# A seven-product feed-forward with a fourth product bank, another order of its work, and its units written out

### Which function is being tuned?

```python
vals = NVFP4_LUT[idx]                     # two 4-bit codes per byte
vals = vals.reshape(N, K // 32, 32) * scales[:, :, None]
...
gate = jnp.einsum('th,nh->tn', xt, Wg)
up = jnp.einsum('th,nh->tn', xt, Wu)
gelu = jnp.tanh(0.7978845608028654 * (gate + 0.044715 * gate ** 3)) * gate * 0.5 + gate * 0.5
inter = gelu * up
out = jnp.einsum('tn,hn->th', inter, Wd)
...
x = x + _L0_ffn_ref(_layernorm(x, axis=-1), ...)
```

### What does the change do?

In all units but the first, p5 goes to a fourth bank (pT, which served the transposes of the first unit), and the first half of the down projection moves ahead of p2. VectorE decodes the next unit at other places in the pair, and ScalarE's and VectorE's split of the second hidden half moves to the next pair. Codes and scales come in three transfers of a third each in place of one. The statistics of token blocks 2 and 3 move to the start of the first unit, and the normalised tokens get a second buffer. The loop is gone: all 16 units are written out.

```diff
 class Decoder:
...
-        self.s_load, self.s_w32 = sem("unit_loaded"), sem("weights32_ready")
+        self.s_load = [sem(f"third_loaded_{c}") for c in range(THIRDS)]
+        self.s_w32 = sem("weights32_ready")
...
     def load(self, sp, g):
 
-        sp.wait_ge(self.s_w32, g * THIRDS + W320)
         unit = bass.ds(g, 1)
-        sp.dma_start(self.codes[:].rearrange("p c n -> p (c n)"),
-                     self.packed[unit].rearrange("a p c n -> p (a c n)")).then_inc(self.s_load, 16)
-        sp.dma_start(self.scale[:].rearrange("p c n -> p (c n)"),
-                     self.scales[unit].rearrange("a k c n -> k (a c n)").unsqueeze(1).to_broadcast([KS, P // KS, THIRDS * D])
-                     ).then_inc(self.s_load, 16)
+        for c in range(THIRDS):
+            sp.wait_ge(self.s_w32, (g - 1) * THIRDS + c + 1 + W320)
+            sp.dma_start(self.codes[:, c], self.packed[unit, :, c].rearrange("a p n -> p (a n)")).then_inc(self.s_load[c], 16)
+            sp.dma_start(self.scale[:, c], self.scales[unit, :, c].rearrange("a k n -> k (a n)").unsqueeze(1).to_broadcast(
+                [KS, P // KS, D])).then_inc(self.s_load[c], 16)
...
     def bits(self, dve, g, c):
-        if c == 0:
-            dve.wait_ge(self.s_load, (g + 1) * 32)
+        dve.wait_ge(self.s_load[c], (g + 1) * 32)
...
# feed_forward
+        xn = [norm.xn, sb("ff_xn_odd", [P, norm.QUARTER, D], F32)]
...
-        DECODED_AT = {0: 0, 2: 1, 3: DOWN}
-
-        def over_groups(engine, body):
-
-            body(0, 0, True, False)
-            with engine.Fori(0, (GROUPS - 2) // 2) as i:
-                for r in (1, 0):
-                    body(i * 2 + (2 - r), r, False, False)
-            body(GROUPS - 1, 1, False, True)
+        def over_groups(body):
+
+            for g in range(GROUPS):
+                body(g, g % 2, g == 0, g == GROUPS - 1)
...
# decoded_hi, the down third
                 if not first:
-                    act.wait_ge(s_d1, (g - 1) * (TB * BT))
+                    act.wait_ge(s_d1, ((g - 1) * TB + 1) * BT)
...
# GpSimd
                 def x_sums(q):
 
                     pool.wait_ge(norm.s_xn, BT * (q + 1))
-                    b12 = norm.xn[:, 2:4, 0:H]
...
+                    past(pool, s_tr, XOPS * q)
+                    b12 = xn[q % 2][:, 2:4, 0:H]
...
                     if first:
                         x_sums(0)
-                        x_sums(1)
                         for q in range(2, TB):
                             norm.reciprocals(pool, q)
+                        for q in range(1, TB):
                             x_sums(q)
...
# TensorE, one pair
                     ahead = first and 0 < tb < TB - 1
+                    p5_bank, p5_free, p4_free = (pB, (s_c11, p + 1), (s_v, p + 1)) if first else (pT, (s_v, p), (s_c11, p + 1))
...
                     product(g, r, tb, first, pC, S2, T2, s_p6)
                     if start:
                         transposes(0, T4)
-                    else:
+                    if ahead:
+                        prepare(0)
+                    before(0, (0, 1, 2, 3))
+                    if not start:
                         pe.wait_ge(s_c21, p)
                     if ahead:
-                        prepare(0)
+                        prepare(1)
                     product(g, r, tb, first, pB, A12, B21, s_p2)
                     if ahead:
-                        prepare(1)
-                    before(0, (0, 1, 2, 3))
-                    if ahead:
                         prepare(2)
-                    pe.wait_ge(s_c11, p + 1)
-                    product(g, r, tb, first, pB, S1, T1, s_p5)
+                    pe.wait_ge(*p5_free)
+                    product(g, r, tb, first, p5_bank, S1, T1, s_p5)
...
-                    pe.wait_ge(s_v, p + 1)
+                    before(1, (2, 3))
+                    pe.wait_ge(*p4_free)
                     product(g, r, tb, first, pB, A22, T4, s_p4)
...
# ScalarE, one pair
                     nc.scalar.activation(q1[:], pA[:], ACT.Copy).then_inc(s_q1, 1)
+                    if not start:
+                        if not first or tb > 2:
+                            act.wait_ge(s_d1, (p - 2) * BT)
+                        hidden_high(p - 1, tb + 1, 1)
...
+                    if not first and tb == 0:
+                        decoded_hi(act, g, r, DOWN, False)
+                    if not first and not last and tb in (1, 3):
+                        decoded_hi(act, g + 1, 1 - r, tb // 2, False)
                     act.wait_ge(s_c12, p + 1)
                     gelu(p, 0)
...
-                    if not first and not last and tb in DECODED_AT:
-                        decoded_hi(act, g + 1, 1 - r, DECODED_AT[tb], False)
+                    if first and tb < 2:
+                        normed_block(tb + 2)
...
                     act.wait_ge(s_c21, p + 1)
                     gelu(p, 1)
...
-                    if not first or tb > 1:
-                        act.wait_ge(s_d1, (p - 1) * BT)
-                    hidden_high(p, tb, 1)
-                    if first and tb + 2 < TB:
-                        normed_block(tb + 2)
...
# VectorE, one pair
+                    if start:
+                        for q in range(2, TB):
+                            moments(q, written)
+                        for q in range(2, TB):
+                            norm.shifts(dve, q)
                     dve.wait_ge(s_q1, p + 1)
                     dve.wait_ge(s_p6, p + 1)
                     sum_of(u2[:], pC, q1[:], s_u2)
...
                         hidden_low(p - 1, tb + 1, 1)
-                    dve.wait_ge(s_p2, p + 1)
-                    sum_of(c_block(0, 0), pB, q1[:], s_c11)
...
-                    if steady:
-                        if tb == 0:
-                            bits(written, h, 0)
-                            values(written)
-                            weights.scaled(rh, 0)
-                        elif tb == 1:
-                            decoded_lo(dve, h, rh, 0)
-                            bits(written, h, 1)
-                            values(written)
-                        elif tb == 2:
-                            weights.scaled(rh, 1)
-                            bits(written, h, DOWN)
-                            values(written)
-                        else:
-                            weights.scaled(rh, DOWN)
-                            decoded_lo(dve, h, rh, 1)
+                    if steady and tb == 0:
+                        bits(written, h, 0)
+                    if not first and tb == 0:
+                        decoded_lo(dve, g, r, DOWN)
+                    if steady and tb == 1:
+                        bits(written, h, 1)
+                        values(written)
+                    if steady and tb == 2:
+                        weights.scaled(rh, 1)
+                        bits(written, h, DOWN)
+                    if steady and tb == 3:
+                        decoded_lo(dve, h, rh, 1)
+                    dve.wait_ge(s_p2, p + 1)
+                    sum_of(c_block(0, 0), pB, q1[:], s_c11)
...
-                    sum_of(v[:], pB, u2[:], s_v)
+                    sum_of(v[:], pB if first else pT, u2[:], s_v)
...
                     sum_of(c_block(0, 1), pA, v[:], s_c12)
...
+                    if steady and tb == 0:
+                        values(written)
+                        weights.scaled(rh, 0)
+                    if steady and tb == 1:
+                        decoded_lo(dve, h, rh, 0)
+                    if steady and tb == 3:
+                        values(written)
+                        weights.scaled(rh, DOWN)
                     hidden(p, 0)
...
-                    if steady and tb == 3:
-                        decoded_lo(dve, h, rh, DOWN)
                     add_previous(0, 1)
...
-                    if first and tb < 2:
-                        moments(tb + 2, written)
-                        norm.shifts(dve, tb + 2)
```

More of the change, by code:

```diff
@@ L943, in shifts, with normed @@
                                             op0=ALU.mult, op1=ALU.mult).then_inc(self.s_shift, 1)
-    def normed(self, X, n):
-        self.nc.scalar.activation(self.xn[:, n % self.QUARTER, :], X[:, n, :], ACT.Identity,
+    def normed(self, X, n, to=None):
+        to = self.xn if to is None else to
+        self.nc.scalar.activation(to[:, n % self.QUARTER, :], X[:, n, :], ACT.Identity,
                                   bias=self.shift[:, n:n + 1], scale=self.rstd[:, n:n + 1]).then_inc(self.s_xn, 1)
@@ L1209, in feed_forward, with x_operand @@
         STEPS = 2 * THIRDS
-        DECODED_AT = {0: 0, 2: 1, 3: DOWN}
-        def over_groups(engine, body):
-            body(0, 0, True, False)
-            with engine.Fori(0, (GROUPS - 2) // 2) as i:
-                for r in (1, 0):
-                    body(i * 2 + (2 - r), r, False, False)
-            body(GROUPS - 1, 1, False, True)
-        def x_operand(k):
-            xn = norm.xn
```

(110 more changed lines are left out.)

### What does the profiler show before the change?

The page is one execution under the profiler, slowest core; times in us unless marked ns, Lnnn a source line. Parts: engine busy times, 40 slices in busy tenths (PEclk is TensorE's granted clock), DMA queues, the critical chain, the costliest instruction groups (busy, mean ns, idle before and its releaser), DMA issues.

```text
span 1680.8 us, 28317 instructions
## 1 busy us (share of the span) xinstructions
PE 1463.0 (87%) x10976; PEld 976.3 (58%) x10976; DVE 1397.0 (83%) x2021; ACT 564.9 (34%) x877; POOL 458.1 (27%) x353
## 2 busy tenths in 40 slices
PE   4778888769999766789999999999999999989998
PEld 3556666424444354556666666666676666666665
DVE  5778898659999976688888888888888878888876
ACT  3756677522232033322222222222222222222221
POOL 3546666646566431200100101101101100100100
PEclk9889999979999878899999999999999999999999
DMA  7556743121111000011011011011011011011002
GB/s 243 152 164 193 203 128 101 40 64 44 38 44 38 13 20 19 1 38 39 1 40 38 1 40 38 1 40 38 1 40 38 1 40 38 1 40 38 1 1 101
DMA packets 60274, 90.75 MB, mean 54 GB/s; under 512 B 4916, under 2 KB 38196, under 8 KB 59608
## 3 DMA queue, kind: packets, MB, share of 16 engines
q1 hardware_dynamic: 52720, 69.76, 13.5%
q10 hardware_dynamic: 7400, 18.89, 4.2%
HBM read 61.31 MB, written 27.26 MB: 53 GB/s over the span
## 4 chain that ended last, share of the span: by engine, by line
DVE 35%; PE 14%; issue 9%; ACT 4%; POOL 1%; DVEq 1%; DMA 1%; SPq 0%; POOLq 0%; ACTq 0%
DVE ff_gate_up L1559 7%; DVE residual L1519 5%; DVE ff_gate_up L1538 4%; PE ff_p_down L1356 4%; PE ff_p_c L1338 3%; PE ff_p_b L1338 3%; PE ff_p_a L1338 3%; DVE ff_p_p_p L1559 3%; DVE ctx_transposed L1543 2%; DVE sign_bits L864 2%; DVE ff_w_lo L1263 2%; DVE weights L874 2%; ACT ff_gate_up L1447 2%; ACT ff_p L1465 2%; DVE magnitude_bits L870 2%
## 5 line engine op out<-in xcount | busy, mean ns | idle before, releaser
L1447 ACT ACTIVATE ff_gate_up<-ff_gate_up 128x512 f32<-128x512 f32 x128 | 80.7, 630 | 610.9 <-DVE ff_gate_up L1559 610.9
L1338 PE MATMUL ff_p_b<-norm_t,ff_w_hi 128*128 128x256 f16 x768 | 211.6, 276 | 51.9 <-DVE ff_gate_up L1559 50.1
L887 POOL TENSOR_TENSOR weight_sums<-weights 128x256 f32<-128x256 f32 x32 | 25.4, 795 | 821.9 <-DVE weights L874 821.9
L1338 PE MATMUL ff_p_b<-ctx_transposed,ff_w_hi 128*128 128x256 f16 x768 | 210.7, 274 | 0.0
L1338 PE MATMUL ff_p_b<-norm_t,ff_w_lo 128*128 128x256 f16 x768 | 210.7, 274 | 0.0
L1015 PE MATMUL p_conv<-pairs_hi,toeplitz_halves 128*128 128x512 f16 x640 | 194.8, 382 | 11.7 <-POOL pairs_lo L1034 11.4
L1356 PE MATMUL ff_p_down<-ff_down_hi,norm_t 128*128 128x512 f16 x512 | 195.3, 382 | 1.5 <-DVE ctx_transposed L1543 1.2
L1356 PE MATMUL ff_p_down<-ff_down_lo,norm_t 128*128 128x512 f16 x512 | 195.1, 381 | 0.0
L1356 PE MATMUL ff_p_down<-ff_down_hi,ctx_transposed 128*128 128x512 f16 x512 | 195.0, 381 | 0.0
L344 POOL TENSOR_TENSOR p_lo<-p,p_hi 128x512 f16<-128x512 f32 x128 | 152.8, 1198 | 122.4 <-ACT p_hi L583 122.2
L1519 DVE SCALAR_TENSOR_TENSOR residual<-ff_p_down,residual 128x512 f32<-128x512 f32 x256 | 163.8, 681 | 0.9 <-PE ff_p_down L1356 0.9
(11 more groups left out here) (172 smaller groups left out, 3400.7 us busy)
## 6 DMA issues: line engine op xcount, KB each, us to landing
qk_rows<-qk SPq DMA_DIRECT2D x96, 128.0 KB, 2.0
qk_stacked<-qk_rows SPq DMA_DIRECT2D x64, 192.0 KB, 2.9
codes<-packed SPq DMA_DIRECT2D x16, 768.0 KB
code_scales<-scales SPq DMA_DIRECT2D x16, 768.0 KB
toeplitz_rows<-norm_t ACTq DMA_DIRECT2D x16, 640.0 KB, 5.1
toeplitz_halves<-toeplitz_rows SPq DMA_DIRECT2D x32, 256.0 KB, 3.0
ctx_natural<-ctx_natural_in ACTq DMA_DIRECT2D x8, 512.0 KB, 3.8
ctx_transposed<-ctx_t ACTq DMA_DIRECT2D x4, 1024.0 KB, 6.2
```

The source lines that it names most:

```text
L1338: last = nc.tensor.matmul(bank[:, c, :], w_[:, r, c, e, w, :], x_[:, tb, x, e, :], start=(n == 0), stop=(n == 5))
L1447: nc.scalar.activation(cc[:, n, 0], cc[:, n, 0], ACT.Gelu_apprx_tanh, scale=GU_OUT).then_inc(s_gelu, 1)
```

### What were the times without the change?

| | before |
|---|---|
| median of 3 runs | 1681.83 us (1680.65 to 1687.28) |
| profiled execution | 1682.67 us, span 1680.8 us |
| TensorE busy in the span | 1463.0 us (87%) |
| VectorE busy in the span | 1397.0 us (83%) |
| ScalarE, GpSimd busy | 564.9 us (34%), 458.1 us (27%) |
| mean granted TensorE clock | 0.959 of full speed |

### What happened to the run time?

The kernel now needs 5.1% less time.

| | before | after |
|---|---|---|
| median | 1684.55 us (1680.65 to 1690.72) | 1599.38 us (1594.60 to 1600.98) |
| span of the profiled execution | 1680.8 us | 1596.9 us |
| first copy of p1 to the copy of p1 of the second unit | 113.0 us | 113.5 us |
| units 1 to 14, from the second pair of unit 1 to unit 15 | 870.5 us | 789.5 us |

The ratio is 0.949, with a 95% interval of 0.945 to 0.953: 85 us less. The last two lines are differences of start times of ScalarE's copy of p1, which runs once per pair; by them 81 us come from the units between the first and the last, and nothing from the first unit. The pair that lies between the two lines, the first of unit 1, took 17.9 us before and 14.9 us after; in it VectorE had waited once for a transfer of scales, 3.1 us, and after the change no wait of VectorE for a transfer is left.

A forecast was written before the change was run, and what follows sets the result against it. The prediction took TensorE to bound the feed-forward part, held up mostly by p5's wait for bank B. Saving 59 us in 14 units and about 10 us in the first, together 69 us, gave 1613 us, range 1585 to 1650 us.

The forecast's parts named there:

- The step that failed: Feed-forward part: TensorE, busy 55.39 of 60 us, waits 48.8 us for bank B; a bank for p5 ends that.
- The sum: Whole kernel: 59 us from 14 units plus about 10 us from the first unit, together 69 us.
- its two terms: 4.2 us saved in each of 14 units, 59 us, and about 10 us in the first unit.
- the two causes that were named: Feed-forward part: p5's own bank ends 48.8 us in 64 waits; removing the loop's turns ends 14.2 us in five.
- The steady units: 14 units: each falls from 63.18 to 59.0 us, as if every pair were as the shortest, 14.74 us.
- The bound of 58.3 us: Time of one unit if TensorE's idle time went altogether: 63.18 x 55.39/60.
- The first unit: TensorE idles some 25 of 80 us there, clock down to 0.81; moving the preparation gives back about 10 us.
- The main way to a slower kernel: Written-out code reaches TensorE late, 2.84 us in each of 56 pairs: 159 us, 1772 us; any slowdown over 0.5%: chance 0.03.
- the milder one: Feed-forward part: VectorE, nearly full, makes TensorE wait in new places, keeping only half of the gain.

### Why was the prediction right in size and wrong in its cause?

**What the gain is.** The forecast was 1613 us, in a range of 1585 to 1650 us; measured were 1599 us. The main cause is one move on ScalarE. In the old kernel the high f16 part of the second hidden half ran ahead of ScalarE's copy of p1, the first product of the next pair, and so u2, VectorE's first sum of a pair, waited 1.2 us in nearly every pair for a product made at the end of the pair before. That one move by itself took the old kernel from 1685.4 to 1632.8 us; taken back alone from the new kernel it cost 50 us, 1649.8 us against 1599.4 us. It was ScalarE's move alone: the low part of that half, VectorE's share of the split, stood behind u2 of the next pair in the old kernel already.

**The step that failed.** The prediction said that TensorE is the engine that the feed-forward part waits for, that its waits of 48.8 us are p5's for bank B (p5 is the product that had to wait for VectorE's sum c11), and that a bank of its own for p5 takes them away. The fourth bank alone changed nothing: 1687.9 us against 1686.1 us (ratio 1.000, 0.997 to 1.003), and with the ScalarE move beside it 1634.3 us against 1632.8 us. The reading was wrong in part: 33.0 of the 48.8 us were p5's, and 15.7 us were p2's for c21, the last sum of the pair before. And the wait was a symptom. With the bank alone p5 waited no longer, 30.9 us less from 733 to 1618 us, but TensorE waited 30.1 us more for c21 and u3, two other sums of VectorE. All of them were late since VectorE's own round with ScalarE took 14.7 to 16.7 us per pair, 62.4 us in a unit of four pairs, while TensorE's work of a pair takes 14.35 us, 57.4 us in a unit (seven products of 1.31 us and two halves of the down projection of 2.59 us, by the new kernel's chain). With the ScalarE move alone p5's wait for c11 fell to 0.8 us on three banks. The sign stood in the old trace: each u2 had 1.18 or 1.97 us of idle time that ended with ScalarE's copy of p1, and the prediction took from these records the length of a pair alone. VectorE, busy for 51 of 60 us and waiting in each round for a partner who waits for it, was the limit.

The prediction also said that VectorE's decoding would no longer stand between c11 and a product that waits for it. In the old order it stood behind c11 (u2 at 948.59 us):

```profile
949.80 0.68 DVE L1559 TENSOR_TENSOR ff_gate_up<-ff_p_b,ff_p 128x512 f32<-128x512 f32 x1
950.40 1.22 DVE L874 TENSOR_TENSOR weights<-magnitude_bits,code_scales 128x1024 f32<-128x1024 f16 x1
```

The change moved decoding ahead of c11 and p5 right behind p2, and the bank makes room for both: with the bank taken out of the new kernel p5 waited 2.1 us a pair for c11.

That the time lies in the range does not bear the step out. The sum took only the end state, a unit without gaps in TensorE, and that state came (57.4 us for 59.0) by another way; and its two terms missed in opposite directions, the steady units by 22 us and the first unit by 10. Of the two causes that were named, the bank alone left the kernel at 1688 us, and writing the units out alone took it to 1675 us.

**The steady units.** The forecast was 59 us (4.2 us in each of 14 units); the traces have 81 us, from 62.4 us a unit where the loop doesn't turn and 63.2 us or more where it does to 57.4 us. The bound of 58.3 us taken from TensorE's busy share was too high: a matmul of 128x256 shows as busy for 0.27 us, but twelve of them back to back take 1.31 us, 0.109 us each, so the busy time at the start of a gap hides a part of it. Of the 81 us the ScalarE move by itself gave 55 us on the old kernel (870.5 to 815.7 us). All the other parts together gave the last 26 us (815.7 to 789.5 us); without the ScalarE move they took the old kernel to 1649.8 us, 36 us less, so the two gains nearly add up. Of the 26 us about 9 are the way of a unit from 58.0 to 57.4 us, and 17 are the six turns of the loop in this stretch, four of 2.0 us, one of 2.9 and one of 6.0, as the old kernel with the ScalarE move shows them. Writing the units out in the old kernel gave 11 us, and no loop was put back into the new one, so this last division is worked out and not shown. The orders of TensorE and VectorE and the three smaller transfers were not tried apart; the transfers can bear on little, as the old kernel's VectorE waited for one only once, 3.1 us.

**What the new orders do.** With the bank taken out of the new kernel it took 1759.4 us, so the down projection ahead of p2 and the decoding ahead of c11 depend on it. What they bring is seen in VectorE's timeline of the new kernel:

```profile
962.58 0.69 DVE L1566 TENSOR_TENSOR ff_gate_up<-ff_p_a,ff_p_p_p 128x512 f32<-128x512 f32 x1
963.19 0.68 DVE L869 TENSOR_TENSOR magnitude_bits<-magnitude_bits,sign_bits 128x1024 uint16<-128x1024 uint16 x1
963.91 1.23 DVE L873 TENSOR_TENSOR weights<-magnitude_bits,code_scales 128x1024 f32<-128x1024 f16 x1
965.05 0.68 DVE L1545 SCALAR_TENSOR_TENSOR ff_gate_up<-ff_gate_up 128x512 f32<-128x512 f32 x1
```

Decoding (963.19, 963.91) now stands between c12 (962.58) and the product that waits for the GELU (965.05), so the idle time of 0.70 us after c12, which the old kernel had in 61 pairs from 700 us on (42.4 us), is left in 18 pairs (12.5 us). Two other waits for ScalarE grow and take a part of that back, to 13.8 us for the high part of the weights and 10.1 us for that of the hidden half, but TensorE has no gap there.

**The first unit.** Moving the preparation was to give 10 us; it gave none (113.0 and 113.5 us). The first pair became 5.5 us longer (32.9 to 38.3 us) and the second 5.3 us shorter (29.1 to 23.8 us). VectorE's timeline of the new kernel in the first pair:

```profile
619.17 2.46 DVE L917 BATCH_NORM_STATS2 ff_stats<-residual 128x6 f32<-128x512 f32 x4
621.67 0.38 DVE L921 BATCH_NORM_AGGREGATE ff_mean_var<-ff_stats 128x2 f32<-128x6 f32 x4
...
622.16 2.46 DVE L917 BATCH_NORM_STATS2 ff_stats<-residual 128x6 f32<-128x512 f32 x4
...
626.36 1.22 DVE L941 SCALAR_TENSOR_TENSOR ff_minus_mean_rstd<-ff_mean_var,ff_rstd 128x4 f32<-128x4 f32 x1 [1.06 <-POOL ff_rstd L935]
...
634.10 0.69 DVE L1566 TENSOR_TENSOR ff_gate_up<-ff_p_b,ff_p 128x512 f32<-128x512 f32 x1
```

The statistics of both blocks and their shift take 619.17 to 627.6 us, the decoding of the down third follows, and c11 comes at 634.10 us; in the old kernel it came at 620.87 us, right behind u2, with the decoding behind it. p5 of the first unit still shares bank B with p2, so TensorE waits 15.5 us for c11, its longest wait of the feed-forward part. Work was carried from one gap of TensorE into another.

**The other side.** The main way to a slower kernel was that written-out code would reach TensorE late, 159 us. It didn't come: from 733 to 1530 us the written-out units show no wait of TensorE for "issue", and the waits at the loop's turn (14.2 us in five) are gone. Nor did the milder one, that VectorE would make TensorE wait in new places: in the same stretch TensorE waits for nothing. The Trainium skill, Runtime: NRT & Kernel Launch, "Instruction fetch mechanics", says that instructions are fetched ahead in sequence and that a taken branch to code outside the fetched window makes the engine wait for a fetch; the trace agrees, with 14.2 us in five waits at the turns before and none after. That they were waits for a fetch is not shown, as the profile names nothing that ended them.

### What carries over to other kernels?

A wait that shows on the busiest engine isn't yet the limit: follow the late producer back, and look for a round of two engines that returns to itself, such as sum, GELU, product, split, copy, next sum. In an engine's fixed order, an instruction that frees another engine's next round belongs ahead of one that only finishes the last round; here that one swap was worth 50 us and a new bank alone nothing. A row that adds up waits for several instructions on one buffer can hide two causes: sort its records by what the engine did just before. Where one change has several parts, each part put alone on the old kernel and one taken alone from the new tells which carries it.

### What did the runs show of the hardware?

VectorE's 16-bit decoding took 0.42 us for 128x512 elements while GpSimd was quiet and 0.94 us while GpSimd summed weights. VectorE in the new kernel, two instructions of either kind:

```profile
972.63 0.42 DVE L862 TENSOR_SCALAR magnitude_bits<-codes 128x512 uint16<-128x512 uint16 x1
972.97 0.42 DVE L863 TENSOR_SCALAR sign_bits<-codes 128x512 uint16<-128x512 uint16 x1
...
988.68 0.94 DVE L863 TENSOR_SCALAR sign_bits<-codes 128x512 uint16<-128x512 uint16 x1
...
990.41 0.94 DVE L863 TENSOR_SCALAR sign_bits<-codes 128x512 uint16<-128x512 uint16 x1
```

GpSimd at the time of the slower ones:

```profile
987.75 0.72 POOL L886 TENSOR_TENSOR weight_sums<-weights 128x256 f32<-128x256 f32 x1 [18.80 <-DVE weights L873]
988.55 0.79 POOL L888 TENSOR_TENSOR weight_sums<-weight_sums,weights 128x256 f32<-128x256 f32 x1
989.30 0.90 POOL L889 TENSOR_TENSOR weights<-weights 128x256 f32<-128x256 f32 x1
990.17 0.90 POOL L891 TENSOR_TENSOR weight_sums<-weights,weight_sums 128x256 f32<-128x256 f32 x1
```

The Trainium skill, SBUF — State Buffer, "Who interferes with whom", says that VectorE in its two-port modes and GpSimd lock a shared pair of ports against each other for a whole instruction; the durations are in line with that, 0.94 us in place of 0.42 us, and GpSimd's last two sums took 0.90 us. The lock itself and the mode of VectorE's instructions no run here shows. The new kernel still has such decoding right behind the scaling that releases GpSimd, in one pair of four; with TensorE busy for all 60 of 60 us around it, no cost of it shows there.

At most turns of the loop TensorE waited 1.7 to 2.0 us, in the old kernel and with the ScalarE move alone. Of that the pairs around a turn showed 0.8 to 1.3 us while the round of VectorE and ScalarE was the limit, and 2.0 us once it was loosened: a cost can hide in part behind a limit and come out as the limit goes. This is not the whole of it: with the bank alone and the round closed, TensorE waited 2.4 to 2.8 us at four turns, and the pairs showed 1.4 to 1.8 us. There a turn also lost clock: behind a wait of 2.47 us the granted clock was 0.73 of full speed from 979 to 983 us, and matmuls of 128x256 that began 0.11 us apart began 0.21 us apart, at half the pace, from 980.9 to 984.1 us. Behind a wait of 1.90 us in the old kernel the clock stayed at 1.00 from 977 to 981 us.
